# Graph attention over 25 node blocks: one eviction for each pair of PSUM banks, and the softmax shift and row sum moved to ScalarE

### Which function is being tuned?

```python
h_src, h_tgt = h[src], h[tgt]                       # h = node_features @ W_node.T
att = jnp.sum(jnp.concatenate([h_src, h_tgt, e], -1) * a, axis=-1)
att = jnp.where(att > 0, att, 0.2 * att)
m = jnp.maximum(segment_max(att, tgt), 0.0)
ex = jnp.exp(att - m[tgt])
denom = segment_sum(ex, tgt) + (num_edges - deg)[:, None] * jnp.exp(-m)
w = ex / denom[tgt]
h_prime = segment_sum(w[:, :, None] * h_src, tgt)   # by node, 4 heads x 32
x = layernorm(x + h_prime)
```

### Which lines change?

The eight PSUM banks become slices of one tensor, so that one ScalarE copy of 800 values a partition evicts both banks of a set, in place of two copies of 400. In the softmax, VectorE no longer subtracts the row maximum from all 256 logits of a node: it writes the negated maximum of each head (`low`), and ScalarE adds it as the bias of the exponential. That makes four exponentials of 64 values in place of one of 256, each with an accumulated row sum (`esum`), which takes the place of VectorE's reduction over `ex`.

```diff
+            low, esum = sb("low", [P, 2, H], F32, c), sb("esum", [P, 2, H], F32, c)
...
-        bank = [ctx.enter_context(nc.psum_tensor(f"bank{i}", [P, BANK], F32)) for i in range(8)]
+        banks = ctx.enter_context(nc.psum_tensor("banks", [P, 8, BANK], F32))
+        bank = [banks[:, i, :] for i in range(8)]
...
-                act.activation(ex[:, j % 2, :, :], am2[:, j % 2, :, :], ACT.Exp)
+                for h in range(H):
+                    act.activation(ex[:, j % 2, h, :], am2[:, j % 2, h, :], ACT.Exp, bias=low[:, j % 2, h:h + 1],
+                                   accum_out=esum[:, j % 2, h:h + 1])
...
-                for d in range(2):
-                    m = act.copy(o[:, d, :, :], bank[i % 3 * 2 + d][:, 0:4 * H * NB].rearrange("p (q i) -> p i q", q=4))
+                i2 = i % 3 * 2
+                m = act.copy(o, banks[:, i2:i2 + 2, 0:4 * H * NB].rearrange("p d (q i) -> p d i q", q=4))
...
-                dve.scalar_tensor_tensor(out=am[:, 0, :, :], in0=negb[:, j, :]...,
+                dve.scalar_tensor_tensor(out=am2[:, v, :, :], in0=negb[:, j, :]...,
                                          scalar=GONE, in1=am[:, 1, :, :], op0=ALU.mult, op1=ALU.add)
                 dve.drain()
-                dve.tensor_reduce(mx[:, 0, :], am[:, 0, :, :], AX.X, ALU.max)
+                dve.tensor_reduce(mx[:, 0, :], am2[:, v, :, :], AX.X, ALU.max)
                 dve.drain()
-                dve.tensor_tensor(am2[:, v, :, :], am[:, 0, :, :],
-                                  mx[:, 0, :].rearrange("p (h o) -> p h o", o=1).broadcast_to([P, H, U]), ALU.subtract)
+                dve.tensor_scalar(low[:, v, :], mx[:, 0, :], -1.0, None, ALU.mult)
                 dve.tensor_scalar(mx[:, 1, :], mx[:, 0, :], 0.0, None, ALU.max)
...
-                dve.tensor_reduce(sm[:, 0, :], ex[:, v, :, :], AX.X, ALU.add)
                 dve.tensor_scalar(sm[:, 1, :], fe[:, v, 1, :], miss[:, j:j + 1], None, ALU.mult)
                 dve.drain()
-                dve.tensor_tensor(sm[:, 2, :], sm[:, 0, :], fe[:, v, 0, :], ALU.mult)
+                dve.tensor_tensor(sm[:, 2, :], esum[:, v, :], fe[:, v, 0, :], ALU.mult)
```

More of the change, by code:

```diff
@@ L1300, in logits_of @@
                 dve.drain()
-                dve.scalar_tensor_tensor(out=am[:, 0, :, :], in0=negb[:, j, :].rearrange("p (o u) -> p o u", o=1).broadcast_to([P, H, U]),
+                dve.scalar_tensor_tensor(out=am2[:, v, :, :], in0=negb[:, j, :].rearrange("p (o u) -> p o u", o=1).broadcast_to([P, H, U]),
                                          scalar=GONE, in1=am[:, 1, :, :], op0=ALU.mult, op1=ALU.add)
                 dve.drain()
-                dve.tensor_reduce(mx[:, 0, :], am[:, 0, :, :], AX.X, ALU.max)
+                dve.tensor_reduce(mx[:, 0, :], am2[:, v, :, :], AX.X, ALU.max)
                 dve.drain()
-                dve.tensor_tensor(am2[:, v, :, :], am[:, 0, :, :],
-                                  mx[:, 0, :].rearrange("p (h o) -> p h o", o=1).broadcast_to([P, H, U]), ALU.subtract)
+                dve.tensor_scalar(low[:, v, :], mx[:, 0, :], -1.0, None, ALU.mult)
                 dve.tensor_scalar(mx[:, 1, :], mx[:, 0, :], 0.0, None, ALU.max)
```

### Where does the old version spend its time?

The page is one execution under the profiler, slowest core; times in us unless marked ns, Lnnn a source line. Parts: engine busy times, 40 slices in busy tenths (PEclk is TensorE's granted clock), DMA queues, the critical chain, the costliest instruction groups (busy, mean ns, idle before and its releaser), DMA issues.

```text
span 1544.3 us, 50235 instructions
## 1 busy us (share of the span) xinstructions
PE 1346.1 (87%) x22570; PEld 985.5 (64%) x22570; DVE 976.9 (63%) x1467; ACT 659.2 (43%) x1550; POOL 109.1 (7%) x102
## 2 busy tenths in 40 slices
PE   3969999997499999999999898956888888788896
PEld 3969999996344454444445788855666666566664
DVE  5379999999300010000011788889999998799993
ACT  3236666665100000001112000017788888788886
POOL 1622111110000000000000000011000000000000
PEclk9999999998799999999999899987999999799998
DMA  6627888866789879959892577720000000000000
GB/s 215 226 79 227 240 247 227 244 171 160 218 287 369 298 265 354 302 170 406 302 354 96 139 209 210 211 65 13 14 14 14 14 14 13 11 15 14 20 11 25
DMA packets 214642, 250.32 MB, mean 162 GB/s; under 512 B 43578, under 2 KB 146487, under 8 KB 214294
## 3 DMA queue, kind: packets, MB, share of 16 engines
q1 hardware_dynamic: 210422, 236.52, 47.3%
q0 software_dynamic: 4000, 10.54, 2.2%
HBM read 197.88 MB, written 49.14 MB: 160 GB/s over the span
## 4 chain that ended last, share of the span: by engine, by line
PE 51%; DVE 22%; DVEq 14%; DMA 6%; issue 4%; ACT 1%; SPq 1%; POOL 0%; ACTq 0%; POOLq 0%
PE bank L684 26%; PE bank L611 8%; DVE Lq L1342 7%; DVEq L1324 5%; DVEq L1298 5%; PE bank L579 4%; PE bank L721 4%; PE bank L569 3%; DMA hib<-slp 2%; DMA drow<-in_dst,rowi 2%; DVEq L1347 1%; DVE L L1161 1%; PE bank L723 1%; DVE Hx L1351 1%; PE bank L753 1%
## 5 line engine op out<-in xcount | busy, mean ns | idle before, releaser
L1013 ACT COPY Att<-bank 128x400 f32<-128x400 f32 x800 | 342.0, 514 | 91.4 <-PE bank L753 90.8
L753 PE MATMUL bank<-Hx,Lq 64*128 64x100 f16 x6400 | 222.6, 215 | 70.0 <-DVE Hx L1351 68.8
L753 PEld LDWEIGHTS bank<-Hx,Lq 64*128 64x128 f16 x6400 | 164.5, 98 | 145.5 <-DVE Hx L1351 78.8
L764 PE MATMUL bank<-Att,xa 128*32 128x128 f32 x5000 | 217.4, 291 | 0.0
L611 PE MATMUL bank<-L,Hw 128*52 128x128 bf16 x4800 | 170.9, 227 | 21.4 <-DVE Hw L1171 14.0
L1351 DVE TENSOR_TENSOR Hx<-Hq,wdup 128x3328 f16<-128x3328 f16 x100 | 184.7, 1889 | 4.1 <-issue 0.4
L895 ACT COPY rows<-bank 116x512 f32<-116x512 f32 x200 | 117.3, 587 | 120.4 <-PE bank L611 95.7
L611 PEld LDWEIGHTS bank<-L,Hw 128*52 128x52 bf16 x4800 | 147.1, 109 | 31.3 <-DVE Hw L1171 15.3
L721 PE MATMUL bank<-Tp,lob 128*128 128x100 bf16 x2418 | 151.0, 209 | 12.1 <-DVE sel L1284 8.3
L721 PEld LDWEIGHTS bank<-Tp,lob 128*128 128x128 bf16 x2418 | 146.4, 99 | 16.9 <-issue 7.7
L684 PE MATMUL bank<-pieces,xs 128*128 128x512 f32 (+1 forms) x350 | 137.9, 554 | 17.8 <-DMA pieces<-adj 17.8
(11 more groups left out here) (173 smaller groups left out, 1246.8 us busy)
## 6 DMA issues: line engine op xcount, KB each, us to landing
pieces<-adj SPq DMA_DIRECT2D x90, 1280.0 KB, 8.6
adj<-rows SPq DMA_DIRECT2D x100, 416.0 KB
lob<-slp SPq DMA_DIRECT2D x26, 992.0 KB, 6.0
ea<-in_edge_attr SPq DMA_DIRECT2D x25, 992.0 KB, 8.2
hib<-slp SPq DMA_DIRECT2D x78, 64.0 KB, 4.8
pieces<-adj SPq DMA_DIRECT2D x15, 320.0 KB, 3.1
lh_d<-dup SPq DMA_DIRECT2D x25, 64.0 KB, 4.8
lhd<-lh_d SPq DMA_DIRECT2D x25, 64.0 KB, 1.8
```

The source lines that it names most:

```text
L753: m = pe.matmul(bank[i % 3 * 2 + d][:, v * H * NB:(v + 1) * H * NB].rearrange("p (h i) -> p h i", h=H), Lq[n % 2][rows, pp, :], Hx[n % 2][ ...
L764: m = pe.matmul(bank[7][h * HD:(h + 1) * HD, 0:P], xa[:, i, h * HD:(h + 1) * HD], Att[j % 2][:, h * NB + i, :], start=(i == 0), stop=(i == ...
L1013: m = act.copy(o[:, d, :, :], bank[i % 3 * 2 + d][:, 0:4 * H * NB].rearrange("p (q i) -> p i q", q=4))
```

### What were the times without the change?

| what | value |
|---|---|
| time, median of 3 | 1551.42 us (1548.02 to 1551.43) |
| the profiled execution: its own time, its span | 1546.07 us, 1544.3 us |
| busy over the span: PE, DVE, ACT | 1346.1, 976.9, 659.2 us |
| busy from 1200 to 1300 us: PE, DVE, ACT | 87.75, 93.06, 82.26 of 100 us |
| mean granted TensorE clock from 1200 to 1300 us | 0.95 of full speed |
| one VectorE operation on 128x4 values (L1308, L1310, L1311) | 0.16 us |

### What happened to the run time?

Faster: a run takes 0.89% less time than it did.

| | kernel before | changed kernel |
|---|---|---|
| time, median of 15 | 1551.68 us | 1538.86 us |
| ratio, 95% interval | 1 | 0.9911 (0.9896 to 0.9927) |
| the profiled execution: its own time, its span | 1546.07 us, 1544.3 us | 1537.61 us, 1535.9 us |
| busy over the span: DVE, ACT | 976.9, 659.2 us | 962.6, 660.4 us |
| first to last logits operation | 1030.4 to 1472.8: 442.4 us | 1034.9 to 1464.2: 429.3 us |

The account below looks back on a forecast made before the run. The prediction took VectorE to pace the attention stage: 0.59 us saved in each of 25 blocks, about 15 us, less 2 us and 2 us, leaves 11 us. It forecast 1540.5 us, range 1532 to 1555 us.

Parts of the forecast that it names:

- That VectorE sets the pace: Attention stage, 1250 to 1282 us: the chain of waits runs through VectorE instructions alone, including the subtraction (0.42 us) and row sum (0.33 us).
- The gross saving: VectorE in the attention stage: 0.26 us at the subtraction plus 0.33 us at the row sum, 0.59 us a block, about 15 us.
- The evictions gaining nothing: ScalarE's copies: 800 values in one instruction take about 0.82 us plus an end of about 0.1 us, against 0.89 us a pair.
- The price of four exponentials: ScalarE, first half of each block: four take 1.7 us against about 0.5 us for one, 1.2 to 1.4 us more.
- The deductions: Taken off the saving: 2 us for the start of the attention stage, 2 us for blocks in which the engines meet.
- The strongest way to the other side: ScalarE delays sets by 1.4 us, through TensorE to VectorE: 25 times 0.8 us slower, about 1571 us; slower by over 0.3%: 0.13.

### Why was the prediction right?

The main cause is the time of VectorE instructions. VectorE paces the attention stage, and the change takes about 0.59 us of its time out of each block: 0.26 us where the subtraction of the maximum became one more operation on four values, and 0.33 us where the row sum left. The interval from the first to the last logits operation, 24 of the 25 blocks, fell from 442.4 to 429.3 us. With the subtraction and the row sum gone from VectorE and ScalarE's work left as it was (an output that is not the reference's) it was 430.0 us. With ScalarE's wide copy and four accumulating exponentials (without the bias), and VectorE's work left as it was, it stayed at 442.4 us, and with the wide copy alone at 442.8 us. When only the row sum was put back into the changed kernel it rose to 436.8 us.

**That VectorE sets the pace** held, and after the change only just. VectorE is busy 93 of 100 us before and 92 after (1200 to 1300 us). The chain of waits there runs through VectorE before; after the change 24 of its 100 us run through TensorE, as the two are nearly level, but VectorE waited for the sets only 0.9 us in the whole stage. TensorE's wait for VectorE's `Hx` fell by 10.7 us over the stage, from 68.8 to 58.1 us.

**The gross saving**, 0.59 us for each of 25 blocks or 15 us, held per block. The row sum was sized from start to start. The subtraction was sized by durations, 0.42 less 0.16 us; from start to start it is 0.34 us (1255.07 to 1255.41), and the operation in its place 0.08 us (1253.78 to 1253.86). That both overlap the next instruction by 0.08 us, so that the difference is 0.26 us either way, was luck. From the third block's logits to the last block's the kernel before took 425.2 us (1047.60 to 1472.8) and the changed one 412.4 us (1051.81 to 1464.2): 0.58 us in each of the 22 blocks. Only 24 blocks count, though. The time after the last logits operation did not shorten (71.5 and 71.7 us), and VectorE is busy only 19 of the last 44 us there in the kernel before. That is 0.6 us too much in the forecast.

**The evictions gaining nothing** held for the kernel's time: with the wide copy alone it took 1551.62 us against 1551.31 us. The size behind it was off. One copy of 800 values was put at 0.92 us by carrying the rate of narrow copies over to it, and it measured 0.82 us. In a row, four wide copies took 3.02 us and eight narrow ones 3.27 us, so that each copy left out is worth about 0.06 us. ScalarE got 1.0 us a block back that the forecast did not count. This did not matter, as ScalarE already waited for TensorE.

**The price of four exponentials**, 1.2 to 1.4 us more a block, measured 1.0 us. It stayed off the path: with the two narrow copies put back into the changed kernel, so that nothing made up for the longer exponentials, the stage took 429.4 us. Even with the exponentials done twice on top of that, ScalarE busy 95 of 100 us, it took 432.0 us, and 2.5 of these 2.6 us are VectorE's waits ahead of the first two blocks.

**The deductions**, 2 us for the start of the stage and 2 us for blocks in which the engines meet, were too large. At the start, from the first logits operation to the first `Lq`, VectorE took 10.31 us before (1030.37 to 1040.68) and 9.97 us after (1034.93 to 1044.90), 0.34 us less where two blocks' savings would be 1.18 us: 0.8 us were lost. These are the waits there, first one of two alike in the kernel before, then two of the changed kernel:

```profile
1036.66 0.42 DVE L1319 SCALAR_TENSOR_TENSOR Z<-ex,Z 128x256 f16<-128x256 f32 x1 [0.19 <-issue]
```

```profile
1041.15 0.43 DVE L1322 SCALAR_TENSOR_TENSOR Z<-ex,Z 128x256 f16<-128x256 f32 x1 [0.64 <-ACT Z L999]
...
1042.18 0.16 DVE L1327 TENSOR_TENSOR sm<-esum,fe 128x4 f32<-128x4 f32 x1 [0.43 <-issue]
```

Only 0.45 us is the price of the exponentials, 0.64 us in place of 0.19 us. The pause of 0.43 us stands at the same operation, also once, in the run where ScalarE kept its single exponential, so the exponentials did not cause it; what did is not shown. In the later blocks the engines do meet, as the forecast had it, but almost nothing was lost by it: VectorE waited 0.9 us for the sets in the whole stage, where 2 us were taken off. The sum by what was measured is 24 times 0.59, or 14.2 us, less 0.8 us at the start: 13.4 us, against 13.1 us in the traces.

The forecast of 11 us thus comes from a gross saving that was 0.6 us too high and deductions that were 3.2 us too high. By the medians the gain is 12.8 us with an interval of 11.3 to 16.1 us; that 11 us was too low rests mainly on the stage's interval in the traces.

**The strongest way to the other side**, ScalarE holding back the sets and passing its delay on to VectorE, would need TensorE's wait for `Hx` to be used up first; that is argued from the waits. In the block shown TensorE waited 2.62 us for it in the kernel before, and it still waited 2.02 us after the change. With the exponentials done twice TensorE did wait 35.7 us for evictions over the stage, but its wait for `Hx` shrank to 25.4 us, and VectorE's work on the blocks came no later. So the first half of that way, from ScalarE to TensorE, is real; the second, from TensorE to VectorE, did not happen at twice the exponentials. At what load it would was not measured.

### What carries over to other kernels?

Price a change on the engine that the chain of waits runs through, instruction by instruction and from start to start, and multiply by the number of blocks in which that engine really is the pace; here that gave 13.4 us for 13.1 us. Work may be moved to an engine that is busy more than 80% of the time, as ScalarE was here, if its waits and the buffers between it and the pace take it up: look at who waits for whom, not at the share of busy time. Then look which engine comes next: here the chain began to touch TensorE, so a further saving on VectorE may bring less than its own time, which no run tried. Where the pipeline fills and nothing is buffered yet, the moved work is paid: 0.45 us here, and 2.5 us more with the exponentials done twice. A shortening on an engine that already waits, such as the wide eviction, only lengthened its wait here; as room for the other move it was not needed either, as the gain was the same without it.

### What did the runs show of the hardware that was not expected?

One ScalarE instruction may read both banks of a pair, 800 values a partition with a step between the banks, at the rate of a single bank: 833 ns on average, against 514 ns for 400 values. So 400 values more cost 0.32 us. The Trainium skill, in "ScalarE: Activation LUTs", section "What ACT_TABLE_LOAD costs", gives an activation with immediate scale and bias 186 ns plus 0.833 ns a value. By that page's figures an estimate for these copies is 852 and 519 ns; the traces agree within 3%.

The bias read from a tile has a price of its own, as a duration and from start to start. Exponentials of 64 values with the accumulator took 364 ns on average with the bias `low` in the changed kernel and 274 ns in the kernel that has only the wide copies and the four exponentials, without that bias. The same section of that page of the Trainium skill puts each per-partition operand at about 93 ns; the 90 ns measured agree. Their starts lay 0.33 us apart with the bias and 0.24 us without. Both kernels have the wide copy; with narrow copies put back, the same exponential read 400 ns on average, with its starts still 0.33 us apart, so a price is safer taken from starts.

Reading the accumulator is an instruction of its own, 213 ns on average in the changed kernel, but it overlaps the exponentials on both sides: the four of a block started 0.33 us apart, with the read included.
